# A graph kernel on one core: the last group of edges has three edges a partition in place of eight

**Trace summary.** One profiled execution on the slowest core, in us unless ns is written; L12 is line 12 of the kernel. 1 busy time (PEld: TensorE's weight loads), 2 busy tenths in 40 slices (PEclk: granted clock), 3 DMA queues, 4 the chain that ended last, 5 costly groups with the idle time before them and its releaser, 6 DMA issues. The chain is left out here.

```text
span 4083.4 us, 80392 instructions
## 1 busy us (share of the span) xinstructions
PE 3045.0 (75%) x19266; PEld 2546.6 (62%) x19267; DVE 2101.0 (51%) x8190; ACT 1600.9 (39%) x3439; POOL 2975.5 (73%) x3194
## 2 busy tenths in 40 slices
PE   7888888888888888888836666666666666666665
PEld 5566666666666666666636666666666666666565
DVE  6577777777777777777743222222222222222222
ACT  4566566565555656555512212122121221112121
POOL 2777777777777777777737777777777777777776
PEclk9899999999999999999978888788878888888888
DMA  7655554555555554555544444444444444444443
GB/s 229 186 136 137 133 141 131 136 134 136 135 133 135 133 140 131 135 133 135 138 80 123 123 117 118 117 121 119 118 117 118 118 122 117 117 117 123 118 117 83
DMA packets 458941, 525.86 MB, mean 129 GB/s; under 512 B 198475, under 2 KB 358647, under 8 KB 458911
## 3 DMA queue, kind: packets, MB, share of 16 engines
q1 hardware_dynamic: 265858, 268.35, 21.8%
q0 software_dynamic: 100352, 208.93, 21.7%
q10 hardware_dynamic: 92701, 48.23, 4.1%
HBM read 471.23 MB, written 53.95 MB: 129 GB/s over the span
## 5 line engine op out<-in xcount | busy, mean ns | idle before, releaser
L1486 POOL DMA_INDIRECT rows<-x_table,src_idx x1568 | 1481.3, 945 | 529.8 <-issue 529.8
L761 POOL DMA_INDIRECT rows<-xl_table,src_idx x1568 | 1483.0, 946 | 484.9 <-issue 461.5
L835 PE MATMUL pA<-wmsg,edge_of 128*128 128x136 f32 x3136 | 408.2, 283 | 132.3 <-DVE edge_of L1176 132.0
L1500 PE MATMUL pA<-edge_of,dst_row 128*128 128x128 f32 x1568 | 305.0, 374 | 231.2 <-DMA rows<-x_table,src_idx 219.7
L835 PEld LDWEIGHTS pA<-wmsg,edge_of 128*128 128x128 f32 x3136 | 381.8, 190 | 143.4 <-issue 140.7
L961 ACT ACTIVATE relu_h<-ph 128x512 f32<-128x512 f32 x392 | 231.1, 597 | 595.9 <-PE ph L793 583.3
L1572 ACT ACTIVATE relu_h<-ph,b 128x128 f32<-128x128 f32 x196 | 72.0, 368 | 980.2 <-PE ph L1536 851.3
L1500 PEld LDWEIGHTS pA<-edge_of,dst_row 128*128 128x128 f32 x1568 | 283.8, 280 | 246.7 <-issue 246.1
L1500 PE MATMUL pT<-node_of,dst_row 128*128 128x128 f32 x1568 | 292.4, 363 | 173.3 <-DMA rows<-x_table,src_idx 167.1
L793 PE MATMUL ph<-node_of,xr_win 128*128 128x512 f32 x784 | 402.9, 638 | 12.4 <-issue 11.2
L1015 ACT ACTIVATE node_of<-dst_row,first_node 128x1024 f32<-128x1024 int32 x196 | 406.6, 2074 | 0.7 <-DVE first_node L1093 0.7
(11 more groups left out here) (185 smaller groups left out, 5439.9 us busy)
## 6 DMA issues: line engine op xcount, KB each, us to landing
dst_row<-in_dst SPq DMA_DIRECT2D x196, 513.0 KB
dst_row<-in_edge_attr SPq DMA_DIRECT2D x195, 512.0 KB
rows<-xl_table,src_idx POOLq DMA_INDIRECT x1568
rows<-x_table,src_idx POOLq DMA_INDIRECT x1568
sums_table<-win ACTq DMA_DIRECT2D x196, 68.0 KB
xr_win<-xr_table SPq DMA_DIRECT2D x196, 64.0 KB
relu_h<-x_table SPq DMA_DIRECT2D x196, 64.0 KB
out_x<-relu_h ACTq DMA_DIRECT2D x196, 64.0 KB
```

Of the source, the lines that this page charges most:

```text
L761: pool.indirect_dma_start(rows[s][:, t, 0:DW], None, xl_table[:, :], bass.IndirectOffsetOnAxis(ap=src_idx[s][:, t:t + 1], axis=0))\
L835: ins = pe.matmul(pA[k][:, 0:WC], edge_of[k][:, t, :], w[:, t, :], start=(t == 0), stop=(t == T - 1))
L1486: pool.indirect_dma_start(rows[s][:, t, 0:D], None, x1_table[:, :], bass.IndirectOffsetOnAxis(ap=src_idx[s][:, t:t + 1], axis=0))\
L1500: ins = pe.matmul(bank, m[:, t, :], one_hot[:, t, :], start=(k == 0 and t == 0), stop=(k == 1 and t == T - 1))
```

**Starting point.**

- time, median of 3 runs: 4084.44 us (4083.83 to 4085.59)
- the profiled execution: 4085.3 us, span 4083.4 us
- GpSimd (POOL) busy: 2975.5 us, 73%
- TensorE (PE) busy: 3045.0 us, 75%
- VectorE (DVE), ScalarE (ACT) busy: 2101.0 us, 1600.9 us
- gathers of layer 0 (L761): 1568, 946 ns each
- gathers of layer 1 (L1486): 1568, 945 ns each
- first gather of layer 1: 2104.38 us
- chain that ended last: POOL L1486 35%, issue 13%, all else under 1% each

**Computes.**

```python
# layer 0: attention over the edges, with self loops, 4 heads of 32
xl, xr = x @ W_l, x @ W_r
e = einsum(leaky_relu(xl[src] + xr[dst], 0.2), att)      # per edge and head
p = exp(e - segment_max(e, dst)[dst])
out = segment_sum(p / segment_sum(p, dst)[dst] * xl[src], dst) + bias + x
x1 = layernorm(x + layernorm(out) * gamma + beta)
# layer 1: sum of neighbours and edge features, then two products
neigh = segment_sum(x1[src] + edge_attr, dst)
h = leaky((2 * x1 + neigh) @ W1 + b1, 0.01) @ W2 + b2
result = layernorm(x1 + h)
```

**Patch.** The number of tiles becomes a function of the group: 8, and 3 for the last one (320 edges on 128 partitions, three a partition). In both layers the last group has three gathers in place of eight, and its operations on every engine cover three tiles. GpSimd's loop is one pass shorter, and its last four groups are written out behind it. In layer 1 the edge features of the last group come in up to three DMAs in place of one, and the table of targets is read by two DMAs and shifted by two subtractions in place of one each.

```diff
+    last_edges = edges - (groups - 1) * G
+    tiles_of_last = -(-last_edges // P)
+    def tiles(g):
+        return tiles_of_last if g.j is None and g.c == groups - 1 else T
...
-                with pool.Fori(0, groups // U) as j:
+                def gather(s, n):
+                    for t in range(n):
+                        pool.indirect_dma_start(rows[s][:, t, 0:DW], None, xl_table[:, :],
+                                                bass.IndirectOffsetOnAxis(ap=src_idx[s][:, t:t + 1], axis=0))\
+                            .then_inc(S(f"gathered0{s}"), 16)
+                with pool.Fori(0, groups // U - 1) as j:
                     for s in range(U):
...
+                        gather(s, T)
+                for s in range(U):
+                    wait_alone(pool, pool_waits, S(f"src_in0{s}"), 16 * (groups // U))
+                    wait_alone(pool, pool_waits, S(f"rows_free0{s}"), groups // U)
+                    gather(s, tiles(Group(None, groups - U + s)))
...
-                    for t in range(T):
+                    for t in range(tiles(g)):
...
-                        ins = pe.matmul(out_t[:, t, :], relu_h[0][:, t, :], att_heads[:, :], start=(t == 0), stop=(t == T - 1))
+                        ins = pe.matmul(out_t[:, t, :], relu_h[0][:, t, :], att_heads[:, :], start=(t == 0), stop=(t == tiles(g) - 1))
...
-                        for t in range(T):
+                        for t in range(tiles(g)):
                             ins = pe.matmul(pA[k][:, 0:WC], edge_of[k][:, t, :], w[:, t, :],
-                                            start=(t == 0), stop=(t == T - 1))
+                                            start=(t == 0), stop=(t == tiles(g) - 1))
...
-                    one_hot = lambda k: v.tensor_tensor(edge_of[k][:, :, :], dst_rel[:, :].unsqueeze(2).to_broadcast([P, T, P]),
-                                                        near_row.unsqueeze(1).to_broadcast([P, T, P]), ALU.is_equal)
+                    one_hot = lambda k: v.tensor_tensor(edge_of[k][:, 0:n_of, :], dst_rel[:, 0:n_of].unsqueeze(2).to_broadcast([P, n_of, P]),
+                                                        near_row.unsqueeze(1).to_broadcast([P, n_of, P]), ALU.is_equal)
...
+                    for p, parts, w in [(0, P, T)] if n == T else shares_of_last:
+                        src = bass.AP(a["edge_attr"].tensor, g.times(G * D, p * n * D), [[n * D, parts], [1, w * D]])
+                        sp.dma_start(attr[s][p:p + parts, 0:w, :].rearrange("p t d -> p (t d)"), src).then_inc(S(f"attr_in{s}"), 16)
...
-                def visit(bank, s, one_hot):
+                def visit(bank, s, one_hot, n):
                     for k, m in enumerate((attr[s], rows[s][:, :, 0:D])):
-                        for t in range(T):
+                        for t in range(n):
                             ins = pe.matmul(bank, m[:, t, :], one_hot[:, t, :], start=(k == 0 and t == 0),
-                                            stop=(k == 1 and t == T - 1))
+                                            stop=(k == 1 and t == n - 1))
```

More of the change, by code:

```diff
@@ L257, in build, with in_tiles, by_head @@
         pA = [pb(f"pA{s}", [P, 512]) for s in range(2)]
[L259 to L264, removed]
+        def in_tiles(t, n=T):
+            return t[:, 0:n * P].rearrange("n (t p) -> n p t", t=n)
+        def by_head(t, n=T):
+            return t[:, 0:H * n].rearrange("p (h t) -> p h t", h=H)
         node_more = prod[:, :, :].rearrange("p t d -> p (t d)")
@@ L269, in build @@
         products, logit = logit_all[:, 0:H * T], logits[:, :]
+        last_step_pen = sb("last_step_pen", [P, H * tiles_of_last + 1])
         back = pT1[:, 3 * P:3 * P + 2 * H]
-        weights = pT1[:, 2 * P:2 * P + H * T].rearrange("p (h t) -> p h t", h=H)
+        weights = by_head(pT1[:, 2 * P:2 * P + H * T])
         near_row = pT2[:, T * NA:T * NA + P]
@@ L468, in _ @@
                 v.memset(step_pen[:, :], -BIG)
+                v.memset(last_step_pen[:, :], -BIG)
                 v.memset(carried[:, :], 0.0)
@@ L792, in product @@
                         by_tile = one_hot.rearrange("n (t p) -> n t p", t=T)
-                        return [pe.matmul(h[:, k:k + 4, :], xr_of[:, :], by_tile[:, k:k + 4, :], start=False, stop=stop)
-                                for k in range(0, T, 4)]
+                        return [pe.matmul(h[:, k:min(k + 4, tiles(g)), :], xr_of[:, :], by_tile[:, k:min(k + 4, tiles(g)), :],
+                                          start=False, stop=stop) for k in range(0, tiles(g), 4)]
                     def further():
@@ L885, in step @@
                         pe.wait_ge(S("run_ready"), g.times(1, 1))
-                        run_h = by_head(run)
-                        pe.transpose(pT1[0:H, 0:P], run_h[:, :, T - 1], ident[:, :])
+                        run_h = by_head(run, tiles(g))
+                        pe.transpose(pT1[0:H, 0:P], run_h[:, :, tiles(g) - 1], ident[:, :])
                         pe.transpose(pT1[0:H, P:2 * P], run_h[:, :, 0], ident[:, :]).then_inc(S("ends_across"), 1)
@@ L955, in relu @@
                 def relu(g):
-                    for half, k in enumerate(range(0, T, 4)):
-                        h = ph[0][:, k:k + 4, :]
+                    for half, k in enumerate(range(0, tiles(g), 4)):
+                        to = min(k + 4, tiles(g))
                         act.wait_ge(S("h_ready"), g.times(2, half + 1))
-                        act.activation(relu_h[0][:, k:k + 4, :], h, ACT.Relu, scale=1.0 - GAT_SLOPE)\
+                        act.activation(relu_h[0][:, k:to, :], ph[0][:, k:to, :], ACT.Relu, scale=1.0 - GAT_SLOPE)\
                            .then_inc(S("relu_ready"), 1)
@@ L1004, in enlarge @@
                     act.wait_ge(S(f"near_in0{g.c % U}"), g.use(16, 16))
[L1005 removed]
+                    n = tiles(g) + 2
+                    act.activation(dst_big[g.c % 2][:, 0:n], dst_near[g.c % U][:, 0:n], ACT.Copy, scale=BIG).then_inc(S("big_made"), 1)
                 def distance(g):
@@ L1098, in further_one_hots @@
                     s = g.c % U
-                    first, ids = first_node[:, s:s + 1], dst_row[s][:, 1:1 + G].rearrange("n (p t) -> n p t", t=T)
+                    first, to = first_node[:, s:s + 1], tiles(g) * P
+                    ids = dst_row[s][:, 1:1 + to].rearrange("n (p t) -> n p t", t=tiles(g))
                     def further():
@@ L1111, in further_one_hots, with pens_of @@
                     further_windows(v, n, span, further)
-                    v.tensor_tensor(last_node[:, s:s + 1], first, dst_row[s][:, G:G + 1], ALU.is_equal)
+                    v.tensor_tensor(last_node[:, s:s + 1], first, dst_row[s][:, to:to + 1], ALU.is_equal)
+                def pens_of(g):
+                    return step_pen if tiles(g) == T else last_step_pen
                 def prepare(g):
-                    big = dst_big[g.c % 2]
+                    big, n = dst_big[g.c % 2], tiles(g)
                     v.wait_ge(S("big_made"), g.times(1, 1))
-                    v.tensor_tensor(by_head(step_pen)[:, :, 1:T], big[:, 1:T].unsqueeze(1).to_broadcast([P, H, T - 1]),
-                                    big[:, 2:T + 1].unsqueeze(1).to_broadcast([P, H, T - 1]), ALU.subtract)\
+                    v.tensor_tensor(by_head(pens_of(g), n)[:, :, 1:n], big[:, 1:n].unsqueeze(1).to_broadcast([P, H, n - 1]),
+                                    big[:, 2:n + 1].unsqueeze(1).to_broadcast([P, H, n - 1]), ALU.subtract)\
                      .then_inc(S("src_taken0"), 1)
-                    v.tensor_scalar(pen_first[g.c % 2][:, :], big[:, 1:T + 1], big[:, 0:1], -1.0, ALU.subtract, ALU.mult)
-                    v.tensor_scalar(pen_last[g.c % 2][:, :], big[:, 1:T + 1], big[:, T + 1:T + 2], None, ALU.subtract)
-                    v.tensor_tensor(is_last[g.c % 2][:, :], big[:, 1:T + 1], big[:, 2:T + 2], ALU.not_equal)\
+                    v.tensor_scalar(pen_first[g.c % 2][:, 0:n], big[:, 1:n + 1], big[:, 0:1], -1.0, ALU.subtract, ALU.mult)
+                    v.tensor_scalar(pen_last[g.c % 2][:, 0:n], big[:, 1:n + 1], big[:, n + 1:n + 2], None, ALU.subtract)
+                    v.tensor_tensor(is_last[g.c % 2][:, 0:n], big[:, 1:n + 1], big[:, 2:n + 2], ALU.not_equal)\
                      .then_inc(S("pens_made"), 1)
@@ L1129, in maxima @@
                     v.wait_ge(S("products_ready"), g.times(1, 1))
-                    linear = rows[g.c % U][:, :, D:DW].rearrange("p t h -> p h t")
-                    v.tensor_tensor(by_head(logit), by_head(products), linear, ALU.add).then_inc(S("logits_made"), 1)
+                    pens, n = pens_of(g), tiles(g)
+                    linear = rows[g.c % U][:, 0:n, D:DW].rearrange("p t h -> p h t")
+                    v.tensor_tensor(by_head(logit, n), by_head(products, n), linear, ALU.add).then_inc(S("logits_made"), 1)
                     v.wait_ge(S("logits_made"), g.times(1, 1))
```

(56 more changed lines are left out.)

71 lines of the change are left out of this document (33 added, 38 removed).

**Estimate beforehand.** GpSimd's gathers were taken to set the pace at the end of layer 1, with a chain of small steps behind the last sum. 4084.44 - 7.5 (layer 1) - 2.0 (layer 0) + 0.4 (GpSimd's written-out end) = 4075.3 us, range 4072.0 to 4079.5.

**After the run.** About level: a run takes 0.24% less time than it did.

The changed kernel takes 4076.68 us (median of 17 runs, 4074.8 to 4081.11) against 4085.83 us before (17 runs, 4083.79 to 4089.01): 9.2 us less, ratio 0.9976, 95% interval 0.9969 to 0.9982, which is 7.4 to 12.7 us. The profiled span went from 4083.4 to 4073.8 us.

A forecast was written before the change was run, and what follows sets the result against it.

The forecast's parts named there:

- The two ends: Ends of layer 1 and layer 0: forecast to gain 7.5 us and 2.0 us.
- the cost of 0.4 us: GpSimd's written-out end, both layers: may cost a few tenths of a microsecond in each, taken as 0.4 us in all.
- That the last gather would no longer be what the last sum waits for: End of layer 1: rows land about 4059.2, small products run until 4063.3, so last sum starts near 4063.5, not 4066.16.
- That the last sum would take 1.5 us at the full clock: Layer 1's last sum: 12 passes in place of 32 take 1.5 us, or 2.7 us if the clock is low.
- the 7.5 and 6.3 that it states: End of layer 1: sum ends near 4065.3 in place of 4072.8, gaining 7.5 us, 6.3 at the low clock.
- That the chain behind the last sum would only move: End of layer 1: the chain of small steps behind the last sum only moves.
- That layer 0 would give 2.0 us: End of layer 0: five eighths of path steps go, some caught by merge work beside it; 2.0 us taken.
- The 0.4 us from the shorter logits: End of layer 0: of the logits' 1.2 us, busy VectorE lets only a part through, about 0.4 us.
- the strongest way in which the kernel could have got no faster: GpSimd loses 4 to 6 us per layer leaving the loop for new code; time then about 4086 us.
- That the first groups would stay as they are: Both layers: the groups before the last, 195 of 196 in each, stay as they are.
- the extra transfer and subtraction at the start of layer 1 would be hidden: Start of layer 1: the extra DMA and subtraction fall where three groups are gathered ahead.

**Why the prediction was right, and where its steps missed.**

The forecast was 9.1 us less, 4075.3 us (4072.0 to 4079.5); measured were 9.2 us less, 4076.68 us, with the kernel before 1.4 us higher in these runs than in its first three. The time lies inside the range. Main cause: the last group of layer 1 needs five gathers and 20 of TensorE's passes less, and both stood on the path at the end of the kernel; that took 6.7 of the 9.6 us between the two profiled spans (31.08 to 24.34 us from the start of the last gather that both kernels have). With eight gathers and 32 passes put back together, the same stretch took 30.67 us.

The 6.7 us are three parts: the last sum started 2.8 us earlier (11.03 us after that gather, in place of 13.84), it reached its add in 1.76 us in place of 6.80, and the chain behind it took 1.1 us more. The 20 passes are only half of the middle part. Without a wait ahead, 20 more passes cost 2.4 us; with eight gathers put back and the 12 passes kept, the sum took 3.08 us. The rest of the 5.0 us is TensorE's clock, which was low behind the wait for the last landing (0.57 granted over the 32 passes) and full without it (1.00).

That 9.1 and 9.2 agree to 0.1 us is luck. The two ends gave 8.5 us in the profiled runs where 9.5 were forecast for them, the cost of 0.4 us did not come, and 1.1 us came from stretches for which nothing was forecast.

**That the last gather would no longer be what the last sum waits for: right.** Before, TensorE waited 2.89 us for the last landing and started the sum at 4066.16. The forecast was that it would start right behind the small products of the group before, about 2.6 us after VectorE's add of that group; it started 2.2 us after it. So the 6.2 us of GpSimd's time are not gained in full: the start moved by 2.8 us, where 2.7 were forecast. With the eight gathers put back and everything else at three tiles, the end of layer 1 took 28.66 us: 4.3 us more than in the changed kernel, and 5.9 us more than with layer 1 changed alone. The second is the fairer pair, as the sum of the group before ran at the full clock in both of its kernels. Of those 5.9 us, 3.8 are the later start and 2.1 the low clock behind the wait.

**That the last sum would take 1.5 us at the full clock: right.** The 12 passes took 0.91 and 0.83 us by the records, 1.6 us together, at a granted clock of 1.00. With 20 more passes put ahead of them, the last add came 2.4 us later. The forecast let the sum end near 4065.3 us; its own start (4063.5) and length (1.5) give 4065.0, and so 7.8 us for this end, or 6.6 at the low clock, in place of the 7.5 and 6.3 that it states. The add behind the sum came 7.9 us earlier, counted from the start of the last gather that both kernels have.

**That the chain behind the last sum would only move: wrong, by 1.1 us.** From the last add to the end it took 10.44 us before and 11.55 after. 0.7 us of it are TensorE's clock. The six passes that close the last window took 0.46 + 0.39 + 0.39 us before, at 2.4 GHz, behind a sum of 32 passes; now they take 0.77 + 0.64 + 0.64 us, at 1.2 GHz, behind a sum of 12. With 20 passes put back ahead of the sum they ran at the full clock again, and the chain took 10.85 us. But the 12 passes alone do not decide it: in the kernel with VectorE's table operation cut in five, they ran mostly at the full clock (0.46 + 0.39 + 0.49 us) behind a sum of 12 as well. The other 0.4 us are a gap in VectorE's queue behind the last add (see the last part). This is why layer 1 gave 6.7 us in the profiled run, not the 7.5 forecast.

**That layer 0 would give 2.0 us: right in size, with one of its three terms missing.** The profiled spans give 1.74 us. The end of layer 0 took 63.2 to 63.7 us in the three traces with eight tiles there, and 60.9 to 61.7 us in four of the five with three tiles (63.0 in the fifth, with its last step at the low clock). The one-hot matrix went from 1.22 to 0.55 us and the message sum from 2.09 to 0.93 us; of these 1.8 us, 1.5 show between the last two windows that are written out. The 0.4 us from the shorter logits did not come: the products of the merge a step before ran at a granted clock of 0.50 in place of 1.00 and took them back. The first two of them, before the change and after it:

```profile
2058.33 0.70 PE L605 MATMUL ph<-sums,ident 128*128 128x256 f32 x2
2057.80 1.22 PE L614 MATMUL ph<-sums,ident 128*128 128x256 f32 x2
```

The step from VectorE's one-hot matrix beside these products to its last logits took 6.2 us in the three traces with eight tiles, and 6.2 to 7.2 us in the three with three tiles and the low clock there. In the two with three tiles and the full clock there it took 5.65 us. So the size of the term was right, and the clock hid it. Five of the gathers are no part of layer 0's gain: with them put back its end took 60.9 us.

**That GpSimd's written-out end costs 0.4 us: wrong, no cost shows.** With that alone done to the kernel before, the ratio was 0.9997 (0.9988 to 1.0007), both ends kept their length to 0.6 us, and in layer 1 no two gathers around the end of the loop started over 1.25 us apart. With it falls the strongest way in which the kernel could have got no faster, that new code behind the loop holds GpSimd up for 4 to 6 us in each layer.

**That the first groups would stay as they are, and that the extra transfer and subtraction at the start of layer 1 would be hidden: wrong, by 0.65 us in the kernel's favour.** One gather there took 2.05 us before and 1.42 after, as it starts under VectorE's subtraction over the table of targets, and with the second transfer ahead of it that operation started 0.6 us later against the gathers (18.80 us after the first one, in place of 18.17). In the kernel before with only GpSimd's end written out, which has no second transfer, the gather took 2.09 us. The remaining 0.8 us that layer 1 won up to its last groups are spread over 47 passes of the loop at 0.02 us; they varied by 1.8 us between the eight traces (the two kernels and six variants), with the same loop in all, so I read nothing from them.

Left open: the changed kernel now shows TensorE's clock where the kernel before hid it. The sum of the group before last, whose end the last landing used to cover, is on the path now. From the start of the last gather before it to its add it took 7.2 to 9.8 us in the eight traces, and that alone can move the end by up to 2.6 us. What decides the clock of that sum in one execution was not tried. In the eight traces it goes with TensorE's wait just ahead of the sum: in the four with 1.1 to 1.6 us of waiting, the sum took 4.0 us from its start to its add, at the full clock; in the four with 2.1 to 3.7 us it took 5.4 to 6.6 us. The wait may be the cause, but no run changed it alone.

**What to carry to other kernels.**

When the producer of a padded last piece gets shorter, the gain is not its own time but the distance to the next thing that the consumer waits for: here TensorE's work on the piece before, so 5 gathers of 1.25 us moved the start of the last sum by 2.8 us. Add what the consumer itself saves, and then look at its clock on both sides of the change. A wait that falls away can give back more than its own length: putting the five gathers back cost 4.3 to 5.9 us, as the work behind the wait ran at the low clock. And less work in a tail can leave the rest of it at the low clock, 0.7 us here. In this kernel the padding of the last group cost only at the ends of the two layers, so read the end of each phase and leave the hundreds of groups between out of the sum.

**What the runs showed of the hardware that I had not expected.**

A gather of GpSimd that starts well inside an operation of VectorE with two inputs in SBUF (1.78 us, 128 x 1560) waits for it. In all seven traces with that operation in one piece one gather started 0.5 to 1.3 us into it, and it ended 0.8 us after VectorE's end: 2125.16 against 2124.34 before the change, 2124.37 against 2123.56 after it. A gather that had started 0.08 us ahead of the operation took its usual 0.95 us, so did one that started 0.04 us behind its start (0.94 us), and with the operation in five pieces none took more than 0.97 us there. The Trainium skill, page "SBUF — State Buffer", section "SBUF: two separate sides", has the rule: VectorE and GpSimd share a port pair that whichever starts first holds for its whole instruction, and an operation of VectorE with two SBUF inputs takes it against a GpSimd operation that reads SBUF. The traces agree in the one direction, with 1.4 to 2.1 us for a gather of 0.94. In the other they show no hold: VectorE's operation took the same 1.78 and 1.79 us whether it started 0.08 or 0.69 us into a gather.

TensorE's clock fell in the stretch behind the shorter sums, in three of the four traces with a last sum of 12 passes; in the fourth, and in all four with 32, the last six products ran at the full clock or mostly so. The windows of the changed kernel at its end and those of the kernel before (us, PE busy (x), PEclk, DMA share, GB/s), the changed one first:

```profile
4060.40:4062.30 1.90, 1.67 (x15) 1.00 0.00 0
4062.30:4066.50 4.20, 1.16 (x8) 0.96 0.06 18
4066.50:4069.00 2.50, 1.62 (x6) 0.50 0.09 26
```

```profile
4066.00:4073.00 7.00, 6.62 (x32) 0.57 0.03 9
4073.00:4077.00 4.00, 1.16 (x8) 1.00 0.01 2
4077.00:4080.00 3.00, 0.91 (x6) 0.82 0.08 22
```

Before, the long last sum itself ran mostly at the low clock, and the small products behind it at the full one (the 0.82 is of a window that runs on behind them; they took 0.46 and 0.39 us); now the sum has the full clock and the last products the low one. The total is still in favour of the short sum, by far.

VectorE's step from the last add to the product that follows it took 1.03 us before the change and 1.43 us in all kernels with the changed layer 1 but one, whether VectorE had waited long for that add or not. The exception (1.02 us) is the kernel with the table in five pieces, whose VectorE program has four more instructions far ahead of this place. The chain shows the 0.48 us as "issue". So it does not go with what the instructions wait for. That it goes with where they lie in the program is a guess from this one exception, and was not tried.
